# Expert stage of a two-layer decoder: the up product transposed, its bias within the Relu, the first weights copied per tile, the merge sums in two tiles

**Profile.** The page is one execution under the profiler, slowest core; times in us unless marked ns, Lnnn a source line. Parts: engine busy times, 40 slices in busy tenths (PEclk is TensorE's granted clock), DMA queues, the critical chain, the costliest instruction groups (busy, mean ns, idle before and its releaser), DMA issues. The chain is left out here.

```text
span 2780.6 us, 49911 instructions
## 1 busy us (share of the span) xinstructions
PE 2399.8 (86%) x16388; PEld 1882.8 (68%) x16388; DVE 1890.5 (68%) x4405; ACT 1516.0 (55%) x3028; POOL 1360.7 (49%) x1313
## 2 busy tenths in 40 slices
PE   5999999579999779999999999877998987799991
PEld 3666667369999645665656656546887776799981
DVE  3888888456566347777777777744777776567773
ACT  3777777445555336676776767753443432223443
POOL 4677777454443164454554545503565554002556
PEclk9999999789999888999999999997999998899996
DMA  2222222152221001111111111114333433446886
GB/s 60 73 74 65 77 63 64 41 167 86 76 60 67 25 18 37 43 41 41 37 44 39 41 41 37 35 33 143 108 122 100 148 119 117 142 140 184 254 252 180
DMA packets 234603, 242.73 MB, mean 87 GB/s; under 512 B 34878, under 2 KB 220480, under 8 KB 234096
## 3 DMA queue, kind: packets, MB, share of 16 engines
q1 hardware_dynamic: 212784, 193.15, 22.8%
q0 software_dynamic: 20480, 46.39, 5.5%
q10 hardware_dynamic: 1088, 0.00, 0.0%
HBM read 133.82 MB, written 101.25 MB: 85 GB/s over the span
## 5 line engine op out<-in xcount | busy, mean ns | idle before, releaser
L1554 DVE TENSOR_REDUCE f_nm<-f_raw 128x4 f32<-128x1024 f32 x256 | 312.8, 1222 | 107.0 <-PE f_raw L1667 104.2
L1390 POOL TENSOR_TENSOR f_hm<-f_hm,f_mhalf 128x64 f32<-128x64 f32 x32 | 366.4, 11450 | 2.7
L1459 ACT ACTIVATE f_PT<-f_sco 128x1024 f32<-128x1024 f32 x256 | 262.2, 1024 | 97.6 <-PE f_sco L1684 97.2
L2393 POOL DMA_INDIRECT d_pick<-expert_out,e_out_slots x128 | 140.3, 1096 | 256.3 <-DMA expert_out<-d_eo 154.2
L916 ACT ACTIVATE b_hT<-b_H,b_b1r 128x512 f32<-128x512 f32 x128 | 88.4, 691 | 162.7 <-PE b_H L1046 146.9
L1684 PE MATMUL f_sco<-f_q4T,f_k4T 64*128 64x256 f32 x1024 | 130.4, 335 | 50.0 <-DMA f_q4T<-f_nmT 35.5
L2412 ACT ACTIVATE d_hh<-d_H 128x512 fp32r<-128x512 f32 x85 | 50.8, 598 | 206.9 <-PE d_H L2498 203.4
L1925 POOL DMA_INDIRECT expert_in<-g_xm,e_slots x128 | 129.9, 1015 | 40.2 <-issue 37.0
L677 PE MATMUL a_bank<-a_w,a_xnT 128*128 128x512 f32 x256 | 128.0, 624 | 21.9 <-ACT a_xnT L394 21.9
L1061 PE MATMUL b_O<-b_w2l,b_hTh 128*128 128x256 f32 x512 | 145.9, 285 | 0.2 <-issue 0.2
L1061 PE MATMUL b_O<-b_w2h,b_hTh 128*128 128x256 f32 x512 | 144.8, 283 | 0.0
(11 more groups left out here) (367 smaller groups left out, 7757.2 us busy)
## 6 DMA issues: line engine op xcount, KB each, us to landing
e_xs<-expert_in SPq DMA_DIRECT2D x85, 256.0 KB
expert_out<-d_eo SPq DMA_DIRECT2D x85, 256.0 KB
x_scratch<-a_x SPq DMA_DIRECT2D x64, 256.0 KB, 2.2
b_w<-in_L_ffn_W_dram SPq DMA_DIRECT2D x16, 1024.0 KB
a_x<-in_x_dram SPq DMA_DIRECT2D x32, 256.0 KB
a_cx<-in_ctx_dram SPq DMA_DIRECT2D x32, 256.0 KB
f_x<-x_scratch SPq DMA_DIRECT2D x32, 256.0 KB
f_q4T<-f_nmT SPq DMA_DIRECT2D x128, 64.0 KB
```

The source lines that it names most:

```text
L1390: g.tensor_tensor(hm[b % 2][:, :], hm[b % 2][:, :], mhalf[:, :], ALU.pow).then_inc(hroot, 1)
L1459: s.activation(PT[n % 3][:, t, :, :], heads(SCO), ACT.Exp, scale=float(DH) ** -0.5).then_inc(probs_ready, 1)
L1554: v.tensor_reduce(nm[:, t, g * HG:(g + 1) * HG], heads(RAW), AX.X, ALU.max, negate=True)\
L2393: g.indirect_dma_start(pick[b % GR][:, t, c, :], None, ex.eo_d[k], bass.IndirectOffsetOnAxis(ap=ex.out_slots[:, b, t, c:c + 1], axis=0), b ...
```

**Timings so far.**

| | before |
|---|---|
| time, median of 3 runs | 2776.13 us |
| the profiled execution's own time | 2782.32 us |
| its span | 2780.6 us |
| TensorE matmuls busy | 2399.8 us (86%) |
| VectorE busy | 1890.5 us (68%) |
| ScalarE busy | 1516.0 us (55%) |
| GpSimd busy | 1360.7 us (49%) |
| mean granted TensorE clock | 0.941 |

**Task.**

```python
# _L1_ffn_ref, the last step of the decoder
xf = x.reshape(b * t, d)                               # 8192 x 256
scores = xf @ gate_w + gate_b
topk_s, topk_i = jax.lax.top_k(scores, 2)
comb = zeros_like(scores).at[arange(n)[:, None], topk_i].add(topk_s)
h = jnp.maximum(jnp.einsum('nd,edh->neh', xf, w1) + b1, 0.0)   # w1: 8 x 256 x 256
eo = jnp.einsum('neh,ehd->ned', h, w2) + b2
out = jnp.einsum('ne,ned->nd', comb, eo)
# the decoder's output is x + out
```

**Change tried.** The up product is computed with w1 as the stationary operand and the tile's transposed tokens as the moving one, so that d_H receives it with the hidden units on the partitions. The four transposes of the sum and its buffer go. The bias b1, loaded by columns, is picked for the tile's expert by VectorE and added by ScalarE within the Relu, one instruction for each half; ScalarE then rounds the result to the high part, and VectorE takes the difference. As the stationary operand, w1's high and low part of the tile's expert are first copied to buffers of the tile, the high one by ScalarE, the low one by VectorE. On VectorE the two sums of a merge are put into the work of two successive tiles, and ahead of the addition of b2. TensorE runs one more up product ahead.

```diff
@@ -1162,12 +1162,12 @@
         self.raw = [sb(f"raw{n}", [P, C, D]) for n in range(self.RAW)]
         self.wh = [sb(f"w{n}h", [P, NE, C, D], F32R) for n in (1, 2)]
         self.wl = [sb(f"w{n}l", [P, NE, C, D], F32R) for n in (1, 2)]
-        self.b = [sb(f"b{n}", [P, NE, D]) for n in (1, 2)]
+        self.b = [sb("b1", [P, NE, C]), sb("b2", [P, NE, D])]
         self.XR = 6
         self.xs = [sb(f"xs{n}", [P, self.TILE // P, D]) for n in range(self.XR)]
         self.xs_loaded = [nc.alloc_semaphore(f"e_xs_loaded{n}") for n in range(self.XR)]
         self.w_d = [a[f"L1_ffn_w{n}"].rearrange("e (c p) n -> p e c n", p=P) for n in (1, 2)]
-        self.b_d = [a[f"L1_ffn_b{n}"] for n in (1, 2)]
+        self.b_d = [a["L1_ffn_b1"].rearrange("e (c p) -> p e c", p=P), a["L1_ffn_b2"].partition_broadcast(P)]
 
     def piece(self, q):
         return q // self.NE, q % self.NE
@@ -1859,7 +1859,7 @@
                     load_expert_weights(n - FIRST)
                 if n - FIRST in (PIECES, PIECES + 1):
                     k = n - FIRST - PIECES
-                    sync.dma_start(ex.b[k][:, :, :], ex.b_d[k].partition_broadcast(P)).then_inc(expert_b_in, 16)
+                    sync.dma_start(ex.b[k][:, :, :], ex.b_d[k], allow_slow_non_contiguous=k == 0).then_inc(expert_b_in, 16)
                 if n >= 5 and ex.block_of(n - 5)[1]:
                     pad(ex.block_of(n - 5)[0])
             sync.wait_ge(table_step, 20)
@@ -2295,16 +2295,17 @@
         sb = lambda name, shape, dt=F32: ctx.enter_context(nc.sbuf_tensor("d_" + name, shape, dt))
         sem = lambda name: nc.alloc_semaphore("d_" + name)
         semn = lambda name, n: [sem(f"{name}{u}") for u in range(n)]
-        TB, UB, HB, OB = [[ctx.enter_context(nc.psum_tensor(f"d_{name}{u}", [P, 512], F32)) for u in range(2)]
-                          for name in "TUHO"]
+        TB, HB, OB = [[ctx.enter_context(nc.psum_tensor(f"d_{name}{u}", [P, 512], F32)) for u in range(2)]
+                          for name in "THO"]
         halves = lambda bank: bank[:, :].rearrange("p (c n) -> p c n", c=2)
 
         ident = sb("ident", [P, P])
         wh, wl, (b1, b2) = ex.wh, ex.wl, ex.b
         xs, xs_loaded = ex.xs, ex.xs_loaded
         xh, xl = [sb(f"xh{n}", [P, C, T * P], F32R) for n in range(2)], [sb(f"xl{n}", [P, C, T * P], F32R) for n in range(2)]
-        up_sb = [sb(f"up{n}", [P, T, D]) for n in range(2)]
-        hh, hl = [sb(f"hh{n}", [P, C, T * P], F32R) for n in range(2)], [sb(f"hl{n}", [P, C, T * P], F32R) for n in range(2)]
+        bias, h32 = [sb(f"bias{n}", [P, 1, C]) for n in range(3)], [sb(f"h32{n}", [P, C, T * P]) for n in range(2)]
+        w1h, w1l = [sb(f"w1h{n}", [P, 1, C, D], F32R) for n in range(3)], [sb(f"w1l{n}", [P, 1, C, D], F32R) for n in range(3)]
+        hh, hl = [sb(f"hh{n}", [P, C, T * P], F32R) for n in range(3)], [sb(f"hl{n}", [P, C, T * P], F32R) for n in range(3)]
         eo = [sb(f"eo{n}", [P, T, D]) for n in range(ER)]
         x5 = [sb(f"x5{n}", [P, T, D]) for n in range(GR)]
         pick = [sb(f"pick{n}", [P, T, 2, D]) for n in range(GR)]
@@ -2313,8 +2314,9 @@
         consts = sem("consts")
         eo_stored = semn("eo_stored", ER)
         xT_psum, xT_high, xT_ready = sem("xT_psum"), sem("xT_high"), sem("xT_ready")
-        up_psum, up_ready = sem("up_psum"), sem("up_ready")
-        hT_psum, hT_high, hT_ready = sem("hT_psum"), sem("hT_high"), sem("hT_ready")
+        up_psum, bias_ready, relu_ready = sem("up_psum"), sem("bias_ready"), sem("relu_ready")
+        h_high, h_ready = sem("h_high"), sem("h_ready")
+        w1_high, w1_low = sem("w1_high"), sem("w1_low")
         out_psum, eo_ready = sem("out_psum"), sem("eo_ready")
         x5_loaded, picked, summed, out_stored = semn("x5_loaded", GR), semn("picked", GR), sem("summed"), semn("out_stored", 2)
         half_sum, weighted = sem("half_sum"), sem("weighted")
@@ -2365,10 +2367,14 @@
                     load(m + XR - 1)
                 if m < N:
                     store(m)
-                for b in merged_after(m - 1) + merged_after(N) * (m == N):
+                for b in merged_after(m - 2):
                     store_out(b)
                     if b + GR < B:
                         load_x5(b + GR)
+            for b in merged_after(N - 1) + merged_after(N):
+                store_out(b)
+                if b + GR < B:
+                    load_x5(b + GR)
             for u in range(2):
                 sync.wait_ge(out_stored[u], 16 * (B // 2))
 
@@ -2405,11 +2411,25 @@
                     act.wait_ge(up_psum, m - 1)
                 s.activation(xh[m % 2][:, :, :], halves(TB[m % 2]), ACT.Copy).then_inc(xT_high, 1)
 
-            def h_high(m):
-                act.wait_ge(hT_psum, m + 1)
+            def w1_of(m):
+                k, j = TILES[m]
+                e = act.value_load(ex.expert[k][0:1, j:j + 1], min_val=0, max_val=NE - 1)
+                if m >= 3:
+                    act.wait_ge(up_psum, m - 2)
+                s.activation(w1h[m % 3][:, :, :, :], wh[0][:, bass.ds(e, 1), :, :], ACT.Copy).then_inc(w1_high, 1)
+
+            def relu(m):
+                act.wait_ge(up_psum, m + 1)
+                act.wait_ge(bias_ready, m + 1)
                 if m >= 2:
-                    act.wait_ge(out_psum, m - 1)
-                s.activation(hh[m % 2][:, :, :], halves(HB[m % 2]), ACT.Relu).then_inc(hT_high, 1)
+                    act.wait_ge(h_ready, m - 1)
+                for c in range(C):
+                    s.activation(h32[m % 2][:, c, :], halves(HB[m % 2])[:, c, :], ACT.Relu,
+                                 bias=bias[m % 3][:, 0, c:c + 1]).then_inc(relu_ready, 1)
+                act.wait_ge(relu_ready, C * (m + 1))
+                if m >= 3:
+                    act.wait_ge(out_psum, m - 2)
+                s.activation(hh[m % 3][:, :, :], h32[m % 2][:, :, :], ACT.Copy).then_inc(h_high, 1)
 
             def weight(b):
                 act.wait_ge(picked[b % GR], 16 * 2 * T * (b // GR + 1))
@@ -2419,12 +2439,18 @@
                                             scale=ex.coef[:, b, t, c:c + 1])
                 last.then_inc(weighted, 1)
 
-            x_high(0)
-            x_high(1)
+            for m in range(2):
+                x_high(m)
+                w1_of(m)
+            relu(0)
+            x_high(2)
+            w1_of(2)
             for m in range(N):
-                h_high(m)
-                if m + 2 < N:
-                    x_high(m + 2)
+                if m + 1 < N:
+                    relu(m + 1)
+                if m + 3 < N:
+                    x_high(m + 3)
+                    w1_of(m + 3)
                 for b in merged_after(m):
                     weight(b)
             for b in merged_after(N):
@@ -2441,19 +2467,19 @@
 
             held = {}
 
-            def add_b1(m):
+            def pick_bias(m):
                 k, j = TILES[m]
                 e = held[m] = dve.value_load(ex.expert[k][0:1, j:j + 1], min_val=0, max_val=NE - 1)
-                dve.wait_ge(up_psum, m + 1)
-                if m >= 2:
-                    dve.wait_ge(hT_psum, m - 1)
-                v.tensor_tensor(up_sb[m % 2][:, :, :], halves(UB[m % 2]),
-                                b1[:, bass.ds(e, 1), :].broadcast_to([P, T, D]), ALU.add).then_inc(up_ready, 1)
+                if m >= 3:
+                    dve.wait_ge(relu_ready, C * (m - 2))
+                    dve.wait_ge(up_psum, m - 2)
+                v.tensor_copy(bias[m % 3][:, :, :], b1[:, bass.ds(e, 1), :]).then_inc(bias_ready, 1)
+                v.tensor_copy(w1l[m % 3][:, :, :, :], wl[0][:, bass.ds(e, 1), :, :]).then_inc(w1_low, 1)
 
             def h_low(m):
-                dve.wait_ge(hT_high, m + 1)
-                v.scalar_tensor_tensor(hl[m % 2][:, :, :], halves(HB[m % 2]), 0.0, hh[m % 2][:, :, :].bitcast(F32),
-                                       ALU.max, ALU.subtract).then_inc(hT_ready, 1)
+                dve.wait_ge(h_high, m + 1)
+                v.tensor_tensor(hl[m % 3][:, :, :], h32[m % 2][:, :, :], hh[m % 3][:, :, :].bitcast(F32), ALU.subtract)\
+                    .then_inc(h_ready, 1)
 
             def add_b2(m):
                 e = held.pop(m)
@@ -2463,30 +2489,38 @@
                 v.tensor_tensor(eo[m % ER][:, :, :], halves(OB[m % 2]),
                                 b2[:, bass.ds(e, 1), :].broadcast_to([P, T, D]), ALU.add).then_inc(eo_ready, 1)
 
-            def merge(b):
+            def add_picked(b):
                 dve.wait_ge(weighted, b + 1)
                 if b >= 2:
                     dve.wait_ge(out_stored[b % 2], 16 * (b // 2))
                 v.tensor_tensor(y[b % 2][:, :, :], pick[b % GR][:, :, 0, :], pick[b % GR][:, :, 1, :], ALU.add)\
                     .then_inc(half_sum, 1)
+
+            def add_own(b):
                 dve.wait_ge(half_sum, b + 1)
                 dve.wait_ge(x5_loaded[b % GR], 16 * (b // GR + 1))
```

(114 more changed lines are left out.)

**Estimate beforehand.** The prediction took TensorE to bound the first stretch and ScalarE, at 3.7 us a tile, the second. Gains of 16 and 14.5 us, less 2 us for longer filling, gave 28 us less: 2748 us, range 2735 to 2767.

**After the run.** New time over old: 0.986, so faster.

| | before | after |
|---|---|---|
| time, median | 2776.56 us (4 runs) | 2737.72 us (4 runs, 2734.23 to 2746.07) |
| ratio to before, 95% interval | | 0.986 [0.9845, 0.9874] |
| the profiled execution's own time | 2782.32 us | 2734.23 us |
| its span | 2780.6 us | 2732.5 us |
| the expert stage: first d_T transposition to the end of the span | 404.3 us | 362.7 us |

The change takes 38.8 us off the median. The two profiled executions differ by 48.1 us, of which 6.4 us lie ahead of the stage, which began at 2376.2 and at 2369.8 us; the stage itself is 41.6 us shorter. The starts of the stage in the other kernels' profiles, from 2368 to 2381 us, do not go with what was changed, so small differences are better read from the stage in a profile than from the whole time.

A forecast was written before the change was run, and what follows sets the result against it.

The forecast's parts named there:

- The first 41 tiles: Expert stage before the merge sums, TensorE always busy: some 41 tiles at 3.42 instead of 3.81 us give 16 us.
- The second stretch: Expert stage once merge sums run: 44 tiles at 3.8 instead of 4.13 us give 14.5 us, ScalarE the limit.
- ScalarE's work on the tile itself: Expert stage: copy of w1's high part, Relu in two halves and rounding of h, estimated at 2.7 us a tile.
- VectorE's work: Expert stage: bias addition removed, copy of w1's low part added; about level at 2.7 us a tile, 3.4 with sums.
- The split sums: Second stretch: splitting the sums over two tiles takes away most of the down product's 0.59 us wait for h.
- The ends of the stage: Start of the expert stage: the longer filling costs 2 us.
- The tail of gathers: End of the expert stage: the tail of gathers stays.
- The way to a slower kernel: Second stretch: in-order ScalarE waits for late gathers, 4.7 us a tile, 2787 us; slower by over 0.2% had chance 0.05.

**Why the prediction was right, and where its sizes were off.**

The kernel became 38.8 us faster (2776.56 to 2737.72 us), where 28 us and a range of 2735 to 2767 us had been forecast. The main cause: in the first half of the expert stage TensorE was full, and the change takes four transposes, four of 32 matmuls, from each tile. With four transposes a tile put back alone, the kernel took 2759.87 us, so they account for 22 of the 38.8 us. The direction and the main cause were as forecast; that 2737.72 us lies in the range is in part luck, since it does so by 2.7 us, and the same kernel took 2734.18 us when measured once more. Below, the second stretch is the tiles from 42 on, while the sums of finished batches (the two gathered halves and the residual) also run.

- **The first 41 tiles: right, undersized.** Forecast were 3.42 us a tile instead of 3.81, 16 us in all. Measured were 3.83 before and 3.30 after, 21.6 us. The transposes gave the 0.44 us read from their spacing (put back, 3.29 became 3.73), and the forecast had shaved 0.05 off that for no reason that any row gave. The rest is a term that the prediction didn't have: before the up product (the product with w1) TensorE looked up the tile's expert, and that lookup went with the transposed product. With a fixed expert there, the kernel before took 3.74 instead of 3.81 us a tile in its profile.
- **The second stretch: the right pace for the wrong reason, so by luck.** Forecast were 3.8 us a tile instead of 4.13, since ScalarE would become the limit at 3.7 us of work and waiting a tile. ScalarE's work on the tile itself came as estimated: 65.5 us for 681 / 28 = 24.3 tiles, 2.7 us a tile; with the weightings it was busy 3.3 us a tile. VectorE's work, put at 2.7 and 3.4 us a tile, came to 2.3 and 3.0. The pace was 3.80 (4.17 before), 15.1 us over 40 tiles. But TensorE waited for tile loads (13.5 us in ten waits), not for ScalarE: with half of ScalarE's weighting left out the kernel took 2735.91 us, the same within the intervals, while one more buffer, each load issued one tile earlier, gave 2722.59 us and left no wait for a load. The change made this wait itself. It transposes three tiles ahead instead of two, with six buffers as before, so the loads lost a tile of their lead. In the wait looked at, the load took 4.6 us from issue to landing and TensorE stood 1.9 us for it; like the other nine loads that were late, it had been issued behind a batch's store and x5 load.
- **The split sums: a real gain, but of uncertain size in the whole.** The prediction let the splitting of the sums over two tiles take away most of the wait for the low part of h. Alone on the kernel before it did: 2763.49 us, 12 us less, with the tiles from 42 to 82 at 3.84 instead of 4.17 us each, most of what the whole change gained there. Put together again in the kernel after, the sums took 2739.26 us, 1.5 us more, which the times cannot tell from nothing, though the stage was 6.6 us longer in its profile. With eight buffers they took 2735.1 against 2725.09 us, 10 us more, and 4.5 us in the stage.
- **The ends of the stage: the wrong sign.** A longer filling was forecast at 2 us more. In the profiles the filling, from the first transposition to the first down product (the product with w2), went from 10.8 to 10.0 us, but that is the clock: it was granted at 0.50 (1.2 GHz) through the whole filling before, and rose to 1.00 within it after, 0.70 on average. With the split alone, where nothing in the filling was changed, it took 8.9 us at 0.67. Against that the change made the filling about 1 us longer, so the forecast had the right sign there. What it left out is the other end: with two up products ahead, the last down products follow one another, and from the start of tile 82 to the last matmul it is 4.6 us instead of 9.5. Together 5.7 us less in these profiles, some 4 us less at a like clock, instead of 2 us more.
- **The tail of gathers: as forecast.** 56.2 us from the start of the last matmul to the end before, 57.6 after.
- **The way to a slower kernel** was ScalarE in order behind late gathers, at 4.7 us a tile in the second stretch and 2787 us. While tiles were in work ScalarE waited only 5.1 us for gathers (35.9 us more behind them, in the tail), TensorE's waits were for loads, and the stretch stayed at 3.80.

By the profiles, first stretch 21.6, the step to the second 0.7, second stretch 15.1 and ends 5.7, less 1.4 for the tail, make the 41.6 us of the stage to within rounding; the forecast's terms were 16, 14.5 and -2. The step that failed in size is the first stretch with the ends, 13 us short, of which 2 us are the clock in the filling; the step that failed in substance is the limit of the second stretch: ScalarE's order was forecast, late tile loads were measured.

The Trainium skill, Perfetto Trace Analysis, section Identifying the Most-Contended Engine, says that TensorE's headroom is judged by its MFU (its share of the peak rate) and the busy time of weight loads rather than by that of matmuls. The traces agree: in the first stretch before, matmuls read 79.95 of 80 us and weight loads 78.90; after, both read 80.00. The missing 1.1 us over 21 tiles, 0.05 us each, is about the lookup that the forecast missed: with the fixed expert, weight loads read 79.72. The section Optimization Strategy of that page says that the same gap coming again on an engine that should be full can mean too few buffers for the next tile. The traces agree here too: the gaps ahead of the transposes, 13.5 us in 10 waits, were gone with eight buffers.

**What to carry to other kernels.**

When a consumer is made to run a tile further ahead, count the lead of its loads again: six buffers, enough before, cost 15 us here by the medians (2737.72 against 2722.59 us with seven) and 7 us in the stage of the two profiles. The waits grow as the pace quickens: with four transposes a tile put back they were 3.5 us instead of 13.5. Look also at what the issuing engine sends ahead of a late load. A gain is worth what the next limit leaves of it: four transposes cost 0.44 us a tile where TensorE was full and 0.06 where it waited. So test each part both alone on the old kernel and undone in the new one, and read small differences from the stage that was changed, since here the time ahead of it varied by 13 us from profile to profile. Look at the granted clock before a few us are put down to a change. An engine whose work grows from 1.1 to 2.7 us a tile, and 3.3 with the weightings, is not a limit where the pace is 3.8; look for which wait ends last, not for what grew most.

**What the runs showed of the hardware.**

Looking up an index on TensorE right before a product, for the address of its operand, is not free although no busy row has it: with a fixed index the tile took 3.74 instead of 3.81 us, seen as a step of 0.36 instead of 0.40 us from the transposes to the product and as weight loads busy 79.72 instead of 78.90 of 80 us. The lookup and the changing address were not told apart.

VectorE copied 512 columns of w1's low part in 0.45 us in the mean, while a difference of two tiles of that size took 0.69 us. The Trainium skill, VectorE: DVE Perf Modes, section Why `tensor_tensor` can't do 2×_2P or 4×, says that an operation on two tensors needs the second read port for its second operand, so that only an operation on one tensor can read with both. The two times agree with it; the ports themselves show in no trace.

The DMA engines stood at 0.91 of their time busy with the split alone and still kept TensorE's pace of 3.82 us a tile; a share of 0.9 was no limit by itself there.

In the filling of the expert stage, behind over 15 us in which TensorE stood, the granted clock was 0.50 (1.2 GHz) in all of 10.8 us in the profile of the kernel before, and 0.67 on average in 8.9 us with the split sums alone: 1.9 us between two fillings of the same work. At 0.50 the up product's matmuls started 0.21 us apart there, at 1.00 0.12 us.
